# Second encoder layer and attention put into one block of instructions

### Which function is being tuned?

```python
def enc(W1, b1, g, be, W2, b2):
    h = gelu(_ln(x @ W1.T + b1, g, be))          # 1024 x 2048
    return (h @ W2.T + b2).reshape(Bsz, 4, 512)  # four tokens of 512
sr, si = enc(er_...), enc(ei_...)
qr, qi = heads(sr @ Wq_r.T + bq_r), heads(si @ Wq_i.T + bq_i)
kr, ki = heads(sr @ Wk_r.T + bk_r), heads(si @ Wk_i.T + bk_i)
vr, vi = heads(sr @ Wv_r.T + bv_r), heads(si @ Wv_i.T + bv_i)
ar = einsum(qr, kr) + einsum(qi, ki)
ai = einsum(qi, kr) - einsum(qr, ki)
w = softmax(sqrt(ar ** 2 + ai ** 2 + 1e-08) * 64 ** -0.5)
out_r, out_i = einsum(w, vr), einsum(w, vi)
```

### What was edited?

The second layer and the attention are put into one block of instructions, so that no barrier stands between them, and the layer's last 16 tiles are issued by the attention's code between its own first steps. On SyncE, raw weight pieces 0 to 3 (q_r and k_r) are loaded behind the fifth of these tiles, and block 0 of s behind the ninth, once the half of h that it lies over has been used; the other eight pieces are loaded after the last stores of s. ScalarE and VectorE split the q_r pieces at the tenth tile, the k_r and q_i pieces after the evacuation of the last half, and the rest between the projections' evacuations. TensorE's first projections wait for the evacuation of the PSUM bank that they write. For this the SBUF is laid out anew: s and q share a tile in which each lies in runs of 512 elements (s over one half of the rows of h, q over the other), where s had lain in runs of 1024 elements per partition; each weight matrix has tiles of its own; the interaction's tiles behind it are reordered too. The arithmetic stays.

```diff
@@ second layer, SyncE @@
-            for a in (N, N + 1):
-                for k in range(KT):
-                    load_w(1, a, 2 * N - 1, k)
-            ... stores of the last half ...
+            for k in range(KT):
+                load_w(1, N, 2 * N - 1, k)
+            last["load_w"] = lambda k: load_w(1, N + 1, 2 * N - 1, k)
+            last["store"] = store_last
...
@@ attention @@
-        s = [[sb(f"s_{e}{part}", [P, DT, N, BLK], F32R) for part in ("hi", "lo")] for e in "ri"]
-        q_r = [sb(f"q_r_{part}", [P, DT, G, N, 32], F32R) for part in ("hi", "lo")]
-        q_i = [sb(f"q_i_{part}", [P, DT, G, N, 32], F32R) for part in ("hi", "lo")]
+        s_and_q = sb("s_and_q", [P, 8, 2, 512], F32R)
...
-                        sp.dma_start(s[e][part][:, :, :, :].rearrange("p d n q -> p (d n q)").bitcast(F32),
-                                     t["sT"][part, e, b].rearrange("p d n q -> p (d n q)"))\
+                        sp.dma_start(s_and_q[:, 4 * e + 2 * part:4 * e + 2 * part + 2, 0, :].bitcast(F32),
+                                     t["sT"][part, e, b].rearrange("p (c d) n q -> p c (d n q)", c=2))\
                             .then_inc(s_loaded[e], 16)
...
-            split.load(sp, 0)
-            split.load(sp, 1)
-            for slot in range(4):
-                sp.wait_ge(t["s_stored"][slot], 32 * 2 * N)
-            load_s(0)
-            for j in range(2, 12):
+            for k in range(KT):
+                before["load_w"](k)
+                if k == 4:
+                    sp.wait_ge(before["turned"], 64)
+                    for j in range(4):
+                        split.load(sp, j)
+                if k == 8:
+                    sp.wait_ge(before["w_used"], SECOND_LAYER - KT + 1)
+                    sp.dma_start(bqk[:, :, :], t["bqk"]).then_inc(consts_loaded, 16)
+                    for slot in range(4):
+                        sp.wait_ge(t["s_stored"][slot], 32 * 2 * N)
+                    load_s(0)
+            before["store"]()
+            for j in range(4, 12):
                 split.load(sp, j)
...
@@ TensorE @@
                     if is_first:
                         pe.wait_ge(split.lo_done, 2 * m + 2)
+                        pe.wait_ge(before["s_lo_done"], NB * (2 * N - 1) + (j + 4) % 8 + 1)
...
+            for k in range(KT):
+                before["products"](k)
             projections(0, True)
             pe.wait_ge(split.lo_done, 12)
             values(0)
@@ ScalarE (VectorE in the same order) @@
-            for j in range(12):
+            for k in range(3, KT):
+                before["hi"](k)
+                if k == 9:
+                    for slot in range(4):
+                        act.wait_ge(t["s_stored"][slot], 32 * 2 * N)
+                    split.hi(act, 0)
+                    split.hi(act, 1)
+            before["evacuate_hi"]()
+            for j in range(2, 6):
                 split.hi(act, j)
             act.wait_ge(consts_loaded, 48)
-            projections_hi(0)
+            for m in range(4):
+                projections_hi(0, (2 * m, 2 * m + 1))
+                if m < 3:
+                    if m == 2:
+                        act.wait_ge(t["s_last_stored"], 32 * DT)
+                    split.hi(act, 6 + 2 * m)
+                    split.hi(act, 7 + 2 * m)
             values_copy(0)
```

More of the change, by code:

```diff
@@ L276, in load_y_unit, with encoder_second_layer @@
                    .rearrange("r p f -> p r f")).then_inc(t["y_loaded"][u % 2], 16)
-def encoder_second_layer(nc, chip, t):
+def encoder_second_layer(nc, chip, t, block):
     RING = 4
@@ L296, in encoder_second_layer @@
         z = t["z"]
-        h_raw = sb("h_raw", [P, 2, 512])
+        ln = sb("ln", [P, 2, 2, KT])
+        b2 = sb("b2", [P, 2 * N * DT])
+        b2_now = sb("b2_now", [P, DT])
+        sb("b_gap", [P, 24])
         h_hi = sb("h_hi", [P, KT, B], F32R)
@@ L304, in encoder_second_layer @@
         s_lo = sb("s_lo", [P, NB, 512], F32R)
-        ln = sb("ln", [P, 2, 2, KT])
-        b2 = sb("b2", [P, 2 * N * DT])
-        b2_now = sb("b2_now", [P, DT])
+        h_raw = sb("h_raw", [P, 2, 512])
         y_loaded = t["y_loaded"]
@@ L342, in encoder_second_layer @@
         FULL = [full_piece(i) for i in range(NB)]
-        block = mem.enter_context(nc.Block())
+        last = t["last"] = {"turned": turned, "w_used": w_used, "s_lo_done": s_lo_done}
         @block.sync
@@ L363, in _, with store_last @@
                         load_w(e, n + 1, N * e + n, k)
-            for a in (N, N + 1):
-                for k in range(KT):
-                    load_w(1, a, 2 * N - 1, k)
[L368 to L373, removed]
+            for k in range(KT):
+                load_w(1, N, 2 * N - 1, k)
+            def store_last():
+                for i, _, dt, half in last_pieces(1):
+                    for part, src, done in ((0, s_hi, s_hi_done), (1, s_lo, s_lo_done)):
+                        sp.wait_ge(done, NB * (2 * N - 1) + i + 1)
+                        sp.dma_start(
+                            t["sT"][part, 1, half * 8:half * 8 + 8, :, dt, N - 1, :].rearrange("b p q -> p b q"),
+                            src[:, i, :].rearrange("p (b q) -> p b q", q=BLK).bitcast(F32)).then_inc(t["s_last_stored"], 16)
+            last["load_w"] = lambda k: load_w(1, N + 1, 2 * N - 1, k)
+            last["store"] = store_last
         @block.gpsimd
@@ L465, in _ @@
                     token(e, n)
[L466 to L469, removed]
+            for k in range(3, KT + 3):
+                hi(1, N, k)
+            evacuate(1, N, 2 * N - 1, last_pieces(0), ACCS + 7 * (N - 2) + 6)
+            last["hi"] = lambda k: hi(1, N + 1, k)
+            last["evacuate_hi"] = lambda: evacuate(1, N + 1, 2 * N - 1, last_pieces(1), ACCS + 7 * (N - 2) + 9)
         @block.vector
@@ L541, in _ @@
             take_bias(2 * N - 1)
[L542 to L545, removed]
+            for k in range(3, KT + 3):
+                lo(KT * (PASSES + N) + k, k)
+            evacuate(2 * N - 1, last_pieces(0))
+            last["lo"] = lambda k: lo(KT * (PASSES + N + 1) + k, k)
+            last["evacuate_lo"] = lambda: evacuate(2 * N - 1, last_pieces(1))
         @block.tensor
@@ L609, in _, with last_products @@
                     token(e, n, False)
[L610 to L614, removed]
+            def last_products(h, k):
+                pe.wait_ge(w_lo_done, KT * (PASSES + N + h) + k + 1)
+                products(k, last_pieces(h), lambda i, b: pe.wait_ge(s_lo_done, NB * (2 * N - 2) + i + 1))
+            for k in range(KT):
+                last_products(0, k)
+            last["products"] = lambda k: last_products(1, k)
 class WeightSplit:
@@ L685, in attention @@
     LAST = NBLK - 1
+    SECOND_LAYER = 2 * (N + 1) * KT + KT
     LAST_BANKS = (6, 7, 0, 1)
@@ L710, in attention @@
         o = [sb(f"o_{part}", [P, N, 2, DT, BLK], F32R) for part in ("hi", "lo")]
+        w = {}
+        for m, part in ((1, 0), (1, 1), (2, 0), (2, 1), (3, 0), (3, 1), (4, 0), (4, 1), (0, 0), (5, 0), (0, 1), (5, 1)):
+            w[m, part] = sb(f"wc{m}_{part}", [P, DT, 512], F32R)
         picked = sb("picked", [P, 2, 16, NV])
-        mask = sb("mask", [P, NV])
         A = G * H
@@ L721, in attention, with s, q @@
         wgt_t = sb("wgt_t", [P, A, N])
-        bqk = sb("bqk", [P, 4, DT])
+        bqk, mask = t["bqk_sb"], t["mask_sb"]
+        split = WeightSplit(chip, "c_w", [t["ri"][:, i, :, :].rearrange("p c f -> p (c f)") for i in range(4)], [
+            (t["wqkv"][m, :, kt:kt + 2, :].rearrange("p k f -> p (k f)"), 1024)
+            for m in range(6) for kt in (0, 2)])
+        split.into([tuple(w[m, part][:, kt:kt + 2, :].rearrange("p k f -> p (k f)") for part in range(2))
+                    for m in range(6) for kt in (0, 2)])
+        def s(e, part, kt):
+            return s_and_q[:, 4 * e + 2 * part + kt // 2, 0, 256 * (kt % 2):256 * (kt % 2) + 256]
+        def q(e, part, dt):
+            return s_and_q[:, 4 * e + 2 * part + dt // 2, 1, 256 * (dt % 2):256 * (dt % 2) + 256]
         def dest(x, m, dt):
-            return (q_r[x][:, dt], k3[x][:, dt, 1], q_i[x][:, dt], k3[x][:, dt, 0])[m]
+            if m % 2:
+                return k3[x][:, dt, 1 if m == 1 else 0]
+            return q(m // 2, x, dt).rearrange("p (g n b) -> p g n b", g=G, n=N)
         consts_loaded = t["consts_loaded"]
@@ L749, in attention @@
         SOFT = 7
+        before = t["last"]
         last = t["last"] = {"proj_done": proj_done, "score_free": score_free, "val_done": val_done, "sum_lo": sum_lo}
@@ L754, in _ @@
         def _(sp):
-            sp.dma_start(bqk[:, :, :], t["bqk"]).then_inc(consts_loaded, 16)
             def load_s(b):
@@ L804, in projections @@
                         pe.wait_ge(split.lo_done, 2 * m + 2)
-                    if not is_first:
+                        pe.wait_ge(before["s_lo_done"], NB * (2 * N - 1) + (j + 4) % 8 + 1)
+                    else:
```

(83 more changed lines are left out.)

### Where does the old version spend its time?

How to read it: one execution, slowest core, us unless ns; L and a number is a source line. 1 busy time by engine, 2 the same in 40 slices (tenths; PEclk the granted TensorE clock), 3 DMA queues, 4 the chain that set the end, 5 groups by cost and what they waited for, 6 DMA issues and landing times. The chain is left out here.

```text
span 3204.2 us, 42198 instructions
## 1 busy us (share of the span) xinstructions
PE 3033.5 (95%) x16336; PEld 2544.0 (79%) x16336; DVE 1472.0 (46%) x2392; ACT 992.8 (31%) x1606; POOL 213.5 (7%) x283
## 2 busy tenths in 40 slices
PE   9999999999999999999799999999899999488886
PEld 7888888887788888888699999999788888256556
DVE  3222222221531135113377666676733442788871
ACT  3111111111621136113333333433423231534432
POOL 4000000000101121012000000000000000000000
PEclk9999999999999999999899999999999999799997
DMA  5222222222643345246512222212624331411100
GB/s 175 76 79 79 77 77 79 79 83 78 182 124 100 101 136 159 76 102 164 178 76 92 105 105 105 81 76 105 217 99 150 139 110 67 143 38 53 59 7 7
DMA packets 138973, 323.17 MB, mean 101 GB/s; under 512 B 22784, under 2 KB 55568, under 8 KB 132752
## 3 DMA queue, kind: packets, MB, share of 16 engines
q1 hardware_dynamic: 112880, 231.85, 21.5%
q0 software_dynamic: 26016, 90.28, 9.4%
HBM read 219.31 MB, written 102.76 MB: 101 GB/s over the span
## 5 line engine op out<-in xcount | busy, mean ns | idle before, releaser
L41 PE MATMUL psum<-w_hi,x_hi 128*128 128x512 f32 x1152 | 449.5, 390 | 8.0 <-DVE w_lo L205 8.0
L42 PE MATMUL psum<-w_lo,x_hi 128*128 128x512 f32 x1152 | 449.2, 390 | 0.0
L43 PE MATMUL psum<-w_hi,x_lo 128*128 128x512 f32 x1152 | 449.1, 390 | 0.0
L41 PE MATMUL psum<-h_hi,w_hi 128*128 128x512 f32 x1024 | 399.7, 390 | 3.8 <-DVE s_lo L502 3.2
L43 PE MATMUL psum<-h_hi,w_lo 128*128 128x512 f32 x1024 | 398.5, 389 | 0.0
L42 PE MATMUL psum<-h_lo,w_hi 128*128 128x512 f32 x1024 | 398.4, 389 | 0.0
L205 DVE TENSOR_TENSOR w_lo<-w_raw,w_hi 128x512 fp32r<-128x512 f32 x144 | 99.1, 693 | 559.8 <-ACT w_hi L171 559.6
L475 DVE TENSOR_TENSOR w_lo<-w_raw,w_hi 128x512 fp32r<-128x512 f32 x176 | 121.6, 692 | 440.0 <-ACT w_hi L417 439.2
L171 ACT ACTIVATE w_hi<-w_raw 128x512 fp32r<-128x512 f32 x144 | 90.8, 631 | 603.5 <-PE psum L43 603.4
L41 PEld LDWEIGHTS psum<-w_hi,x_hi 128*128 128x128 f32 x1152 | 216.9, 188 | 53.1 <-DVE x_lo L220 7.9
L417 ACT ACTIVATE w_hi<-w_raw 128x512 fp32r<-128x512 f32 x176 | 110.8, 630 | 464.9 <-PE psum L43 455.9
(11 more groups left out here) (260 smaller groups left out, 6018.6 us busy)
## 6 DMA issues: line engine op xcount, KB each, us to landing
w_raw<-in_w SPq DMA_DIRECT2D x320, 256.0 KB, 2.6
y_scratch<-y_rows POOLq DMA_DIRECT2D x64, 256.0 KB, 2.3
z<-y_scratch POOLq DMA_DIRECT2D x16, 1024.0 KB, 6.5
oT_scratch<-o_hi SPq DMA_DIRECT2D x16, 1024.0 KB, 3.9
oT_scratch<-o_lo SPq DMA_DIRECT2D x16, 1024.0 KB, 5.9
oT_hi<-oT_scratch SPq DMA_DIRECT2D x16, 1024.0 KB, 10.4
oT_lo<-oT_scratch SPq DMA_DIRECT2D x16, 1024.0 KB, 12.1
ri_in<-RI_scratch SPq DMA_DIRECT2D x8, 2048.0 KB, 8.1
```

Of the source, the lines that this page charges most:

```text
L41: pe.matmul(out, a_hi, b_hi, start=start, stop=False)
L42: pe.matmul(out, a_hi, b_lo, start=False, stop=False)
L43: return pe.matmul(out, a_lo, b_hi, start=False, stop=stop)
```

### What were the times without the change?

| | us |
|---|---|
| median of 3 runs | 3205.28 |
| lowest and highest | 3204.51, 3206.98 |
| profiled execution, time | 3205.78 |
| profiled execution, span | 3204.2 |

### Faster or slower?

| | before | after |
|---|---|---|
| median, us | 3205.81 (16 runs) | 3199.30 (16 runs) |
| lowest and highest | 3200.77, 3212.0 | 3194.58, 3208.29 |
| profiled execution's span | 3204.2 | 3198.0 |

The account below looks back on a forecast made before the run. TensorE was taken to bound the kernel; 20.7 us at the seam above matmul time less 3.5 us of new waits gave 17.2 us saved, hence 3188 us, range 3184.5 to 3195.

Parts of the forecast that it names:

- 20.7 us of the seam: Seam between second layer and value products: 17.3 us of stop plus 3.4 stand above the matmul time.
- the wait for the q_i weights: TensorE after q_r and k_r: q_i weights, loaded behind the last eight stores, cost a wait of some 3 us.
- the clock has no reason to fall: TensorE at the seam: q_r products follow the layer at once, so no lower clock level is expected.
- the term, 3.5 us with the 0.5 for the value weights: Waits left at the seam: some 3 us for q_i weights, perhaps 0.5 for value weights, 3.5 off the gain.
- 4.2 us for a load: Basis for the q_i weights' landing estimate: a load of 512 KB alone lands in 4.2 us.
- just 0.9 us before the product that needs it: Steady block of the loop: the second part of s lands 4.2 us after 1686.02, 0.9 us before its product.
- a rival: Loop's s loads in 2 KB runs: if landing took 6.7 us, 15 blocks wait 1.6 us each, 24 us, for 3212.
- The other rival, a starved ring of the layer's weights: Layer's weight ring starved while 4 MB more pass through the same queue; upper part of the range, no separate size.

### Why was the prediction right in its direction and wrong in its size?

The change made the kernel 6.5 us faster (3205.8 to 3199.3 us), and the prediction had said 17 (3188, no higher than 3195).

**Main cause of the outcome.** Without the barrier, TensorE's stop of 17.3 us at the seam (the stretch from the second layer's last product to the attention's first value product) goes away, but two new costs ate 13.0 us of the gain. The q_i weights, which the attention's products need third, were queued behind the last stores; this cost a wait of 5.4 us and 2.2 us of low clock behind it. And s, the layer's result that the attention loads block by block, was now loaded in two 2 KB runs per partition instead of one of 4 KB, which cost the loop over the blocks 5.4 us. With the q_i loads ahead of the stores and s in 4 KB runs, and the rest of the change as it is, the kernel took 3187.4 us, 17.8 below the kernel before; with only the loads moved it took 3194.3, with only the 4 KB runs 3192.9.

**Right: the stop was the barrier's and the loads', and it could be hidden.** TensorE went from the layer's last product to the q products without a wait in the kernel after. The prediction put 20.7 us of the seam above the time that its products need (17.3 of stop, 3.4 of low clock and small waits), and this held: the kernel with both repairs reached its first value copy 19.2 us sooner after the last half's first evacuation than the kernel before (29.5 instead of 48.7 us), 1.4 of the missing 1.5 being a wait for the value weights. That this repaired kernel came out at the forecast 3188 is no hit: the forecast was for a kernel that has both costs.

**Wrong: the wait for the q_i weights was sized at 3 us, and no lower clock was reckoned behind it.** The prediction saw that these loads come behind the stores, estimated that they land near 1553 to 1555 us, and said that the clock has no reason to fall. They landed at 1555.6 and 1556.9 us, and the splits of the second took until 1559.2. TensorE, done with the products before at 1553.95, stood 5.4 us. Then the products started 0.21 us apart: 23 steps took 5.0 us where they take 2.8 at 0.12, a loss of 2.2 us. So the term, 3.5 us with the 0.5 for the value weights, was 7.6. That the wait was for these weights, and for their place in the queue, is shown by the run in which only the order of loads and stores was changed (3194.3 us): the wait and the low clock vanished, and 1.7 us came at the value weights.

Two readings were short here. The prediction took 4.2 us for a load alone, but that was the second of a block's loads with the first in flight; behind the stores the q_i loads took 6.0 and 6.4 us from issue to landing. And it didn't ask when they would be issued: in the kernel before, SyncE was at its eight store issues from 1540.6 to 1548.4 us, and the first instructions behind the barrier started at 1548.8 and 1549.0, so by the order in time the barrier there waited for these issues too. In the kernel after the q_i loads went out at 1549.6. What isn't shown is whether the late issue or the stores' data ahead of them set their landing; the DMA engines were 0.85 to 0.94 busy from 1545 to 1555 us.

The Trainium skill's page "TensorE: Matmul & The Clock Gate" ("Wait — 56ns, not 53.3ns?") says that products start N ÷ 1.2 GHz apart while the array is cold; an estimate from it for 256 columns is 213 ns. The trace agrees, with 0.21 us. For the warm clock the same section gives N ÷ 2.4 GHz plus 2.5 ns, an estimate of 109 ns; here it is 0.12 us, so the measurement decides, and a product at the low level costs 1.8 times one at the full level, not twice.

**Wrong: the 2 KB runs of s were put at nothing in the sum, and they were a cost.** The prediction saw that in the kernel before an s load landed just 0.9 us before the product that needs it, but left the runs to a rival and the upper part of its range. (The 0.9 us used other blocks' landing time; in that block the load took 4.4 us, a margin of 0.7.) The margin was smaller than what the runs took. The load that the products wait for is the second of the four of a block. It was issued 0.2 us later, since an issue took 0.55 us instead of 0.35, and landed 5.3 us after its own issue instead of 4.3 (medians of the loop): 1.2 us in all. Eight blocks waited 0.6 us each on average, and the loop grew from 668.0 to 673.4 us. With the same runs put into the kernel before and nothing else, the kernel was 5.8 us slower (3211.0) and its loop took 673.8 us; with 4 KB runs in the kernel after, its loop took 668.8. The other rival, a starved ring of the layer's weights, stayed small: 0.4 us of waits for them from 1480 us to the seam.

By the Trainium skill's page "DMA: Bandwidth & Descriptors" ("Specifications") a transfer of 512 B or more goes at line rate, by which 2 KB runs would have cost nothing. No run here shows rates alone, but the load that landed 1.0 us later after its issue, and the loop's waits, show that this rule isn't enough. The same page ("Why a DMA increments its semaphore by 16 and not by 1") says that one descriptor moves one contiguous run; the 8192 packets more of the kernel after agree with that.

**The sum on the profiled executions.** 20.7 us of the seam above the matmul time, less 5.4 (wait), 2.2 (clock) and 0.6 (TensorE reached the seam that much later) is 12.5 at the first value copy; less 5.4 in the loop is 7.1 at its end; the spans differ by 6.2. The 0.6 and the last 0.9 are no more than what executions differ by: over the six profiled executions the last half's first evacuation starts between 1539.8 and 1541.3 us, and from the last value copy to the end are 945.6 to 948.5 us.

What stays open: why a load in 2 KB runs lands later (of the 1.0 us after its issue at most 0.2 is the longer issue itself), and why the cost varies (waits for s of 4.7 us in the loop of one profiled execution with these runs, 10.2 in that of another whose q_i loads came earlier).

### What carries over to other kernels?

When a load is moved behind stores on a queue, look at how long their issues and their data hold it up, and not only at when the stores' own data are ready: a load that the critical path needs goes ahead of stores that nobody waits for yet. Here that order alone removed a wait of 5.4 us. When a tile's layout is bent to make a prefetch possible, count what the new layout does to every later load of the tile; a loop whose loads land just in time can pay for it turn after turn, as eight blocks did here. A layout that kept the long runs cost nothing that the runs show: block 0 of s only had to wait for four more tiles of the layer's weights.

### What did the runs show of the hardware?

Eight stores of 256 KB in 256-byte runs held SyncE's queue for 8.4 us; single issues took 0.4 to 2.4 us. In the loop an s load of 512 KB was issued in 0.33 to 0.36 us with 4 KB runs and in about 0.55 with 2 KB runs, and the second load of a block landed 4.8 us behind the first one's issue with 4 KB runs and 6.0 with 2 KB runs (medians of the kernels before and after). After a stop of 5.4 us TensorE came back at the lower clock level (a mean granted clock of 0.57 from 1560 to 1565 us), and a product of 256 columns started 0.21 us after the one before it instead of 0.12; behind a stop of 1.7 us in another run the granted clock stayed at 1.00.
